# Sixteen linear-attention sequences and a routed feed-forward layer: prefix sums in other banks, the choice of experts in two halves, fewer gates

## The edit

The prefix sums of a tile go to two banks of 512 columns instead of three of 384; the denominators of both tiles go to a fifth bank with matmuls and a multiply of their own. The sixth bank holds small scratch tiles, which serve as one operand in the choice and in the quotient. The epsilon is added on VectorE instead of ScalarE, and the second norm's shift is made on ScalarE instead of VectorE. GpSimd's loop no longer waits for the end of each VectorE step, and its order is changed. The choice is split into two functions called in different steps, the weight casts are placed one by one, and the last group's logits and choice stand before the first block.

```diff
-    PLB = 3
+    PLB = DH // 2
...
-    SPREAD = 7
+    SPREAD = 6
     part_of = [0 if t < T1 else 1 for t in range(NT)]
 
     SCATTERS = 2 * NT
-    CASTS = {1: 3, 2: 3, 3: 2, 4: 2, 5: 2, 6: 2, 7: 2}
-    LOWS = {2: 3, 3: 3, 4: 2, 5: 2, 6: 2, 7: 2, 8: 2}
-    KV_AT = {0: 6, 1: 7, **{s: s + 4 for s in range(4, 12)}}
+    CASTS = {**{s: (3, 3) for s in range(2, 7)}, 7: (2, 0)}
+    LOWS = {3: 3, 4: 3, 5: 3, 6: 3, 7: 3, 8: 1}
+    KV_AT = {0: 6, 2: 7, **{s: s + 4 for s in range(4, 12)}}
     KV_BEFORE = 6
-    X_AT = {7: 2, 8: 3, 9: 4, 10: 3, 11: 4, 12: 6, 13: 6, 14: 6, 15: 6}
-    assert sum(CASTS.values()) == sum(LOWS.values()) == 2 * E
+    X_AT = {8: 2, 9: 3, 10: 3, 11: 3, 12: 6, 13: 6, 14: 7, 15: 7}
+    assert sum(a + b for a, b in CASTS.values()) == 2 * sum(LOWS.values()) == 4 * E
...
-        rd = ps[:, 6, 0:TPU * H].rearrange("p (a h) -> p a h", a=TPU)
+        in_scratch = [0]
+
+        def scratch(*shape):
+            n = math.prod(shape)
+            in_scratch[0] += n
+            assert in_scratch[0] <= 512
+            piece = ps[:, 5, in_scratch[0] - n:in_scratch[0]]
+            names = "abcd"[:len(shape)]
+            sides = dict(zip(names, shape))
+            return piece.rearrange(f"p ({' '.join(names)}) -> p {' '.join(names)}", **sides)
+
+        MOST = max(GROUPS) * TPU
+        rd = scratch(TPU, H)
+        ps_iota = scratch(E)
+        ps_br = scratch(E)
+        ps_lg = scratch(MOST, E)
+        ps_others = scratch(MOST, E)
+        ps_second = scratch(MOST, E)
...
-                pool.wait_ge(step_done, s)
-                if s in KV_AT:
-                    kv_products(KV_AT[s])
-                if s == 2:
+                if s == 1:
                     add_bproj(2)
                 if s == 3:
                     add_bproj(3)
+                if s == 2:
+                    pool.wait_ge(scale_done, 1)
                 for n in range(low, low + LOWS.get(s, 0)):
                     weights_low(n)
                 low += LOWS.get(s, 0)
-                if s >= 2:
-                    power_2(s - 2)
+                if s in KV_AT:
+                    kv_products(KV_AT[s])
                 if s == 5:
                     token_ids()
+                if 2 <= s < 13:
+                    power_2(s - 2)
...
+            for n in range(sent, TOP * T1):
+                scatter_x(n)
             power_2(U - 2)
             power_2(U - 1)
-            fifth = TOP * (T1 + TPU * GROUPS[FIRST])
-            for n in range(sent, fifth):
+            for n in range(TOP * T1, SCATTERS):
                 scatter_x(n)
-            scatter_y(0)
-            for n in range(fifth, SCATTERS):
-                scatter_x(n)
-            for n in range(1, NBLK):
+            for n in range(NBLK):
...
-            def denominator(u):
-
-                act.wait_ge(red_done, (u + 1) * TPU)
-                nc.scalar.activation(rd[:, :, :], nd[:, u % 2].rearrange("p a (j h) -> p a j h", j=NPL)[:, :, DH, :], ACT.Identity,
-                                     bias=den_eps[:, :]).then_inc(den_done, 1)
...
             def statistics(u):
 
                 act.wait_ge(x2_done, u + 1)
-                nc.scalar.activation(tiles(mean, u), tiles(sums, u), ACT.Copy, scale=-UNIT / D).then_inc(mean_done, 1)
+                nc.scalar.activation(tiles(mean, u), tiles(sums, u), ACT.Copy, scale=-1.0 / D).then_inc(mean_done, 1)
                 act.wait_ge(mean_done, u + 1)
                 for a in range(TPU):
                     t = u * TPU + a
-                    ins = nc.scalar.activation(v[:, t], x[:, t], ACT.Square, bias=mean[:, t:t + 1], scale=UNIT,
+                    ins = nc.scalar.activation(v[:, t], x[:, t], ACT.Square, bias=mean[:, t:t + 1],
                                                accum_out=squares[:, t:t + 1])
                 ins.then_inc(squares_done, 1)
                 act.wait_ge(squares_done, u + 1)
-                nc.scalar.activation(tiles(var, u), tiles(squares, u), ACT.Identity, bias=ln_eps[:, :]).then_inc(var_done, 1)
+                nc.scalar.activation(tiles(var, u), tiles(squares, u), ACT.Identity, scale=1.0 / (D * X_SCALE ** 2),
+                                     bias=ln_eps[:, :]).then_inc(var_done, 1)
 
             def norm_2(u):
+                act.wait_ge(rstd2_done, u + 1)
+                for a in range(TPU):
+                    t = u * TPU + a
+                    ins = nc.scalar.activation(shift[:, 1, t:t + 1], rstd[:, 1, t:t + 1], ACT.Copy, scale=mean[:, t:t + 1])
+                ins.then_inc(shift2_done, 1)
...
-                denominator(s)
                 if s - 3 in ended_by:
                     copy_logits(ended_by[s - 3])
+                between, behind = CASTS.get(s, (0, 0))
+                for n in range(cast, cast + between):
+                    cast_weights(n)
                 copy_yT(s)
                 if s >= 1:
                     statistics(s - 1)
...
                     nc.scalar.activation(b1s[:], b1T[:], ACT.Copy, scale=sc[:, 17:18]).then_inc(b1s_done, 1)
                 if s >= 2:
                     norm_2(s - 2)
-                for n in range(cast, cast + CASTS.get(s, 0)):
+                for n in range(cast + between, cast + between + behind):
                     cast_weights(n)
-                cast += CASTS.get(s, 0)
+                cast += between + behind
...
             norm_2(U - 2)
+            copy_x2T(U - 2)
+            norm_2(U - 1)
             copy_turned(0)
             copy_turned(1)
+            copy_x2T(U - 1)
             hidden(0)
-            copy_x2T(U - 2)
+            copy_logits(NG - 1)
             copy_turned(2)
-            norm_2(U - 1)
             hidden(1)
             copy_turned(3)
             for n in range(NBLK):
                 if n + 2 < NBLK:
                     hidden(n + 2)
-                if n == 0:
-                    copy_x2T(U - 1)
-                if n == 1:
-                    copy_logits(NG - 1)
...
-                q = qk[:, t, 0:D].unsqueeze(1).unsqueeze(1).broadcast_to([P, 3, PLB, D])
-                nc.vector.tensor_tensor(m_s[:, a].rearrange("p (b j n) -> p b j n", b=3, j=PLB),
-                                        ps[:, 3 * a:3 * a + 3, 0:PLB * D].rearrange("p b (j n) -> p b j n", j=PLB),
+                q = qk[:, t, 0:D].unsqueeze(1).unsqueeze(1).broadcast_to([P, 2, PLB, D])
+                nc.vector.tensor_tensor(m_s[:, a, 0:DH * D].rearrange("p (b j n) -> p b j n", b=2, j=PLB),
+                                        ps[:, 2 * a:2 * a + 2, :].rearrange("p b (j n) -> p b j n", j=PLB),
                                         q, ALU.mult).then_inc(m_done, 1)
 
+            def multiply_denominators(s):
+                dve.wait_ge(den_pfx_done, s + 1)
+                nc.vector.tensor_tensor(m_s[:, :, DH * D:NPL * D], ps[:, 4, 0:TPU * D].rearrange("p (a n) -> p a n", a=TPU),
+                                        tiles(qk, s)[:, :, 0:D], ALU.mult).then_inc(m_done, 1)
+
             def reduce(s, a):
-                dve.wait_ge(m_done, s * TPU + a + 1)
+                dve.wait_ge(m_done, 3 * s + 3)
...
-                dve.wait_ge(den_done, s + 1)
-                link(nc.vector.reciprocal(rd[:, :, :], rd[:, :, :]))
+                link(nc.vector.tensor_scalar(rd, ndp[:, :, DH, :], DEN_EPS, None, ALU.add))
+                link(nc.vector.reciprocal(rd, rd))
                 if s >= 2:
                     dve.wait_ge(yT_done, s - 1)
                 nc.vector.tensor_tensor(y_s[:, par].rearrange("p a (h j) -> p a j h", j=DH), ndp[:, :, 0:DH, :],
-                                        rd[:, :, :].unsqueeze(2).broadcast_to([P, TPU, DH, H]), ALU.mult).then_inc(y_done, 1)
-
-            def shift_2(u):
-                dve.wait_ge(rstd2_done, u + 1)
-                nc.vector.scalar_tensor_tensor(out=tiles(shift[:, 1], u), in0=tiles(mean, u), scalar=1.0 / UNIT,
-                                               in1=tiles(rstd[:, 1], u), op0=ALU.mult, op1=ALU.mult).then_inc(shift2_done, 1)
...
+            def places_of(g):
+
+                n, gt = group_tiles(g), tiles_of(g)
+                if g < NG - 1:
+                    return ps_lg[:, 0:n], ps_others[:, 0:n], ps_second[:, 0:n], ps_br, ps_iota
+                return lg[:, gt], r8[:, 1, 0:n], hot[:, 1, gt], br_s[:, :], iota8[:, :]
+
+            def top(g, values, best, where):
+
+                n = group_tiles(g)
+                iota_t = places_of(g)[4].unsqueeze(1).broadcast_to([P, n, E])
+                link(nc.vector.tensor_reduce(best, values, AX.X, ALU.max))
+                link(nc.vector.tensor_tensor(r8[:, 0, 0:n], values, best.unsqueeze(2).broadcast_to([P, n, E]), ALU.is_equal))
+                link(nc.vector.tensor_tensor(r8[:, 2, 0:n], iota_t, r8[:, 0, 0:n], ALU.mult))
+                link(nc.vector.tensor_reduce(where, r8[:, 2, 0:n], AX.X, ALU.min))
+
+            def one_hot(g, where, out):
+
+                n = group_tiles(g)
```

(191 more changed lines are left out.)

## The computation

```python
def attn(x):                                     # on layernorm(x)
    q, k, v = split(x @ W_attn + b_attn, 3)
    q, k = elu(q) + 1, elu(k) + 1                # per head
    for t in range(256):                         # a prefix sum over tokens
        kv += k[t][..., :, None] * v[t][..., None, :]
        ksum += k[t]
        y[t] = (q[t] @ kv) / (q[t] . ksum + 1e-6)
    return y @ W_proj + b_proj

def ffn(x):                                      # on layernorm(x)
    route_w = softmax(x @ Wr + br)               # 8 experts
    mask = the two largest of them
    routed = route_w * mask / sum(route_w * mask)
    h[e] = relu(x @ W1[e] + b1[e])
    return sum over e of routed[e] * (h[e] @ W2[e] + b2[e])

x = x + attn(layernorm(x))
x = x + ffn(layernorm(x))
```

## The kernel as it stood

| | before |
|---|---|
| median of 3 runs, us | 377.17 (376.92 to 378.98) |
| profiled execution: own time, span, us | 378.61, 376.8 |
| PE busy, us | 307.4 (82%) |
| DVE busy, us | 298.4 (79%) |
| POOL busy, us | 259.0 (69%) |
| ACT busy, us | 215.7 (57%) |
| chain that ended last | PE 33%, POOL 27%, issue 19%, DVE 10%, DMA 5%, ACT 4% |

### One profiled run, no edit

The page is one execution under the profiler, slowest core; times in us unless marked ns, Lnnn a source line. Parts: engine busy times, 40 slices in busy tenths (PEclk is TensorE's granted clock), DMA queues, the critical chain, the costliest instruction groups (busy, mean ns, idle before and its releaser), DMA issues.

```text
span 376.8 us, 8381 instructions
## 1 busy us (share of the span) xinstructions
PE 307.4 (82%) x2470; PEld 247.8 (66%) x2473; DVE 298.4 (79%) x605; ACT 215.7 (57%) x628; POOL 259.0 (69%) x254
## 2 busy tenths in 40 slices
PE   4889998698959975998795589799999999999200
PEld 4678775465737654676464468689999999998100
DVE  6888999867787666786889548998888888888176
ACT  2778403467665844055144767457777777775073
POOL 3749999649866998787637674577777777666400
PEclk9899999699989999699698579999999999999855
DMA  8990000000000000001101242214333333211298
GB/s 220 347 257 14 2 0 0 0 4 0 1 2 0 14 23 29 22 22 45 42 21 51 84 129 69 62 53 130 101 101 100 95 102 94 79 44 46 57 401 247
DMA packets 23958, 29.26 MB, mean 78 GB/s; under 512 B 3806, under 2 KB 18569, under 8 KB 23916
## 3 DMA queue, kind: packets, MB, share of 16 engines
q1 hardware_dynamic: 18934, 19.02, 17.3%
q0 software_dynamic: 4544, 9.38, 7.7%
q10 hardware_dynamic: 438, 0.33, 0.3%
HBM read 16.04 MB, written 12.67 MB: 76 GB/s over the span
## 4 chain that ended last, share of the span: by engine, by line
PE 33%; POOL 27%; issue 19%; DVE 10%; DMA 5%; ACT 4%; SPq 1%; POOLq 1%; ACTq 0%; DVEq 0%
POOL y_rows L549 18%; PE ps L1236 12%; POOL x_rows L512 5%; PE ps L1235 5%; PE ps L1207 4%; DMA qk<-y_rows 3%; POOL wraw L483 2%; PE ps L1209 2%; DVE work L896 2%; PE ps L1240 1%; POOL rstd L502 1%; DVE sc L865 1%; PE ps L1201 1%; PE ps L1280 1%; PE ps L1270 1%
## 5 line engine op out<-in xcount | busy, mean ns | idle before, releaser
L549 POOL DMA_INDIRECT y_rows<-kvt,yid x78 | 74.7, 958 | 28.9 <-issue 19.5
L718 ACT ACTIVATE ps<-ps,b1s 128x256 f32<-128x256 f32 x156 | 60.1, 448 | 35.6 <-PE ps L1383 35.5
L512 POOL DMA_INDIRECT x_rows<-rows,pos_i x64 | 63.4, 990 | 24.9 <-issue 17.8
L1114 DVE CAST wraw<-ps 128x1024 f16<-128x1024 f32 x39 | 47.7, 1224 | 15.2 <-ACT ps L718 12.5
L1236 PE MATMUL ps<-kvt,tri 128*128 128x384 f32 (+1 forms) x96 | 38.3, 514 | 14.3 <-DVE work L896 14.3
L1118 DVE TENSOR_TENSOR wraw<-ps,wraw 128x1024 f16<-128x1024 f32 x39 | 47.8, 1224 | 1.3
L1381 PE MATMUL ps<-wraw,w1h 128*128 128x256 f16 x156 | 43.4, 278 | 5.4 <-DVE wraw L1118 5.4
L896 DVE TENSOR_TENSOR work<-ps,qk 128x1152 f32<-128x1152 f32 x32 | 42.3, 1351 | 3.1 <-PE ps L1240 2.6
L1400 PE MATMUL ps<-w,wraw 128*128 x312 | 44.5, 220 | 0.0
L1401 PE MATMUL ps<-w,wraw 128*128 x312 | 44.0, 220 | 0.0
L1382 PE MATMUL ps<-wraw,w1h 128*128 128x256 f16 x156 | 43.4, 278 | 0.0
(11 more groups left out here) (230 smaller groups left out, 767.9 us busy)
## 6 DMA issues: line engine op xcount, KB each, us to landing
wraw<-x_rows SPq DMA_DIRECT2D x39, 130.0 KB
qk<-y_rows SPq DMA_DIRECT2D x8, 512.0 KB, 7.1
wraw<-in_L_ffn_W_dram SPq DMA_DIRECT2D x1, 2048.0 KB, 11.5
out_dram<-x SPq DMA_DIRECT2D x8, 256.0 KB, 4.5
x<-in_L_attn_x_dram SPq DMA_DIRECT2D x3, 512.0 KB, 8.0
y_rows<-kvt,yid POOLq DMA_INDIRECT x78, 2.3
x_rows<-empty SPq DMA_DIRECT2D x9, 130.0 KB, 3.2
x_rows<-rows,pos_i POOLq DMA_INDIRECT x64, 2.3
```

The costliest lines, as they stand in the source:

```text
L512: nc.gpsimd.indirect_dma_start(out=x_rows, out_offset=bass.IndirectOffsetOnAxis(ap=pos_i[:, c, t:t + 1], axis=0), in_=rows[:, t, :], in_of ...
L549: nc.gpsimd.indirect_dma_start(out=y_rows, in_=ysb[:, n % YG, g], in_offset=None, out_offset=bass.IndirectOffsetOnAxis(ap=yid[:, n, g:g + ...
L718: ins = nc.scalar.activation(o, o, ACT.Relu, bias=b1s[:, bass.ds(e * HC + c, 1)])
L1114: nc.vector.tensor_copy(hh[:, n % 2], inner(n)).then_inc(hi_done, 1)
```

## Timing with the edit

Change in run time: +0.96%.

The changed kernel takes 381.93 us (median of 11 runs, 379.52 to 384.24) against 378.24 us for the kernel before on the same chips (11 runs). The ratio is 1.0096, with a 95% interval of 1.0069 to 1.0124: it is slower, by about 1%, where 363 us was forecast. The profiled execution took 383.62 us, with a span of 381.9 us.

What follows compares the result with a forecast made beforehand. The loop was taken as bounded by TensorE's 117.0 us and GpSimd's 115 us: 139 - 20.7 + 4 = 122 us, some 4 us put back, about 13 us gained. With transition and blocks, 377.2 - 13 - 1 = 363 us, range 353 to 372.

Steps and rivals of the forecast that it cites:

- the two waits taken off VectorE: Loop, 68 to 207 us: removing VectorE's waits for the epsilon (14.9 us) and the shift (5.8 us) saves 20.7 us.
- 4 us of added work: Loop: a small epsilon addition, a third multiply and a second one-hot add some 0.3 us a step.
- 4 us put back: Loop: some 4 us returned to the sum for steps where ScalarE or GpSimd comes last.
- about 13 us: Loop, 68 to 207 us: the net gain forecast for this stretch.
- late powers: Loop: ungated GpSimd, taking powers behind products and low parts, makes ScalarE's second norm late, so the loop gains nothing.
- 2 us lost before the first block: Transition, 207 to 229 us: the last logits and last choice before the first block add perhaps 2 us.
- 3 us won in the blocks: Blocks: their first iterations lose the last logits and choice, saving about 3 us.
- The way to a slower kernel that was named: Loop gains nothing as the second norm comes late; transition grows 5 us: 382 us; chance of slower 0.09.

## Review

### Why the prediction was wrong

- **What the change cost, and the main cause.** VectorE's gain in the loop was eaten by collisions with GpSimd. The subtraction that makes the low halves of the rows, an operation with both operands in SBUF, took 1.21 us instead of 0.42 in the mean in the loop, and once 4.91 us, ending when GpSimd's products had ended (4.2 us a pair): 9.5 us more on VectorE. With one operand of that subtraction read from PSUM (and its values therefore wrong) and nothing else altered, the changed kernel took 375.05 us instead of 381.93. So 6 to 7 us of the time are this collision. It left the loop ending 0.5 us later than before, and the new order behind the loop then made the kernel slower by its 1%.
- **What let the collision in.** The changed kernel lets GpSimd run on without waiting for the end of each VectorE step, no longer has VectorE wait for GpSimd's power right ahead of that subtraction, and orders GpSimd's work anew. With nothing but the gates removed, the kernel before went from 378.3 to 388.2 us, with 10.9 us more on other small operations of VectorE, most of them with both operands in SBUF; the subtraction itself kept its 0.42 us. With the gates left in and the two waits removed, the subtraction rose to 0.60 us. So the gates are shown to be worth 9.9 us in the kernel before; which of the three opened the way in the changed kernel is not shown, and the changed kernel with its gates put back was not run.
- **The step that failed: the two waits taken off VectorE, 20.7 us, less 4 us of added work and 4 us put back, leave about 13 us.** The sum has no term for what GpSimd's new freedom does to VectorE. The removed gates stood only among the ways to a slower kernel, and there for late powers; the term that was put at nothing measured 9.5 us of VectorE's time, 6.9 us of the kernel's. The rows hinted at it: the same subtraction took 411 to 421 ns in all of its 16 instances before, with GpSimd busy for 104 of 139 us, so something kept the two apart. The added work was priced rightly, at 0.3 us a step (the large multiplies lost a ninth of their elements, 1152 to 1024, and not an eighth).
- **The removed waits were handed back in part.** VectorE came up to 5.8 us earlier through the sixth step, but the first half of the choice stands at the end of a step and needs logits that TensorE makes after its prefix. VectorE waited 10.6 us there in the loop. With both halves in the next step, on top of the operand in PSUM, the kernel took 370.92 us instead of 375.05. The forecast had put 4 us back "for steps where ScalarE or GpSimd comes last": the right size for this one item, by luck, since no term of the sum was this wait.
- **The transition was mis-sized.** Forecast were 2 us lost before the first block and 3 us won in the blocks. The way from the last quotient to the first conversion grew from 14.6 to 21.1 us, and the blocks gave back 2 us of it. With the old order put back alone the changed kernel took 378.51 us instead of 381.93, so the new order costs about 3.4 us net. The forecast had counted the work moved, but not that the first block stands behind it in the engines' order: ScalarE started the block's hidden part 3.3 us later (222.88 against 219.62 us), and VectorE's first conversion then waited for the end of the choice.
- **The way to a slower kernel that was named.** It gave 382 us, next to the 381.93 measured, and that is mostly luck. Its transition, 5 us longer, is near the 6.5 us of the trace. In the loop it had the second norm late. TensorE did wait 8.7 us for that norm, against 0.3 before, but with the collision alone removed it still waited 7.6 us while the kernel was 6.9 us faster. What this wait costs was not tested.
- **What was right, and what stays open.** Both waits disappeared, TensorE's work stayed the same, and with the collision alone removed the loop ended 6.9 us earlier than before (199.73 against 206.60 us); with the choice moved as well, 10.6 us (195.99), against the 13 of the forecast. The collision, the transition and the choice, measured one by one, come to 6.9 + 3.4 + 4.1 = 14.4 us, of the 19 us from 381.9 down to the forecast 363; all three at once were not run, and no run shows where the rest lies.

### What to carry to other kernels

A wait that looks like pure loss, a gate or a hand-over, may be what keeps two engines off each other; before it is removed, list the operations that would then overlap, and compare their longest instance with their median. Where VectorE and GpSimd run side by side, give VectorE's small operations an operand or the output in PSUM, and look at the others afterwards: when the epsilon's addition was taken out, the collision moved to the next operation that had both operands in SBUF (the quotient, 0.83 us in the mean with that addition and 1.31 without). An engine that comes earlier gains only as far as its next input is also earlier: look for the next consumer in program order, here the choice.

### What the runs showed of the hardware

- An operation of VectorE with two SBUF operands stood still while GpSimd worked on operands in SBUF: 0.20 us became 2.13, 0.42 became 4.91. Operations with one operand in PSUM did not (the large multiplies, 1.21 to 1.23 us in all 32 instances), nor did reductions (1.34 us).
- The addition of a constant from SBUF to SBUF, with a single tensor operand, also suffered: 965 ns in the mean against 195 with its output in PSUM. The same section counts `tensor_scalar` among the operations that can contend in a two-port mode; the numbers agree with it.
- A VectorE operation that waits does not always get its turn when GpSimd goes from one operation to the next. In the changed kernel the subtraction did at 129.03 us, within the first product of a pair, and ended between the two, at 130.62 us (the pair ran from 128.21 to 132.62). At 137.85 us, within the first of a pair that ran from 135.99 to 140.21, it did not: it took 2.65 us and ended after the second. The record of the one at 153.19 us starts 0.4 us ahead of a first product and ends after the second. With the waits off in the kernel before, an addition that takes 0.17 us at its shortest took 5.69 us beside four GpSimd operations in a row. So the loss can be longer than one GpSimd operation, and in these traces the longest ones were. What decides the turn no run shows.
- After TensorE had stood for 4.72 us, its granted clock was 0.50 from 159.3 to 163.2 us, and four matmul pieces took 3.75 us instead of 1.96. So what a collision costs TensorE can be more than the wait, though no run isolates the stand as the reason for the lower clock.
